# Row buffers for sixty tiles, a ring of 24, expert registers six tiles ahead, and twelve expert tiles placed inside the routing

## The edit

Tiles 0 to 59 get row buffers of their own (unused parts of the normed input), and the ring holds 24 rows, the added ones in a free part of the one-hot buffer. The expert numbers are loaded six at a time into two sets of registers, one set while the other is in use, in place of twelve at once. The loop over tiles 60 to 131 has three passes of 24. The first list's expert numbers and codes are computed ahead of most weight transposes, and all of these are done before the ranks of the third quarter. Tiles 0 to 11 are worked in groups of three between the steps of the routing of quarters three and four, on TensorE, ScalarE and VectorE alike; they use three PSUM banks in turn, and the later weight and match products use one bank in place of two.

```diff
@@ -48,21 +48,25 @@
 NTOK = B * T
 
 NT = (2 * NTOK + E * (SLOT - 1)) // SLOT
-UNROLL = 12
+UNROLL = 24
 GG = 3
-GSLOTS = 4
+GSLOTS = 8
 GBUF = GG * GSLOTS
 QA = 2
 NA = -(-(2 * QA * QB * T - E * (SLOT - 1)) // SLOT)
 NB = NT - NA
-UNROLLED = 4 * UNROLL
+NEARLY = 12
+UNROLLED = 60
+REGS = 6
 OUT_OF_LIST = 999.0
 OB = 8
 OG = 4
 ON_ACT = 16
 PER_Q = ON_ACT // OG
 BITS = 8
-assert NT % GG == 0 and UNROLL % GBUF == 0 and NT <= 256 and NA <= UNROLLED
+PASSES = (NT - REGS - UNROLLED) // UNROLL
+assert NT % GG == 0 and UNROLL == GBUF and NT <= 256 and NA <= UNROLLED <= B
+assert UNROLLED + PASSES * UNROLL == NT - REGS and UNROLLED % REGS == 0 and UNROLL % (2 * REGS) == 0
 
 
 def groups():
...
+        rows += [BIG[:, at + n * D:at + (n + 1) * D] for n in range(GBUF - len(rows))]
 
         RTh, RTl = (a[:, :, 0:4 * T].rearrange("p h (g t) -> p h g t", g=4) for a in (xh, xl))
         yh, yl = (a[:].rearrange("p w n -> p (w n)")[:, 0:HB * D].rearrange("p (b d) -> p b d", b=HB) for a in (wh, wl))
...
@@ -284,17 +289,25 @@
         PK = (P[4], P[7], P[7], P[7])
         PT = P[4]
         PRT = P[5]
-        XP = (P[0], P[1], P[2], P[3], P[6], P[7])
+        XP = (P[0], P[1], P[6], P[2], P[3], P[7])
         total_at, base_at, count_at, eid_at = P[2][:, 400:401], P[2][:, 402:403], P[2][:, 384:384 + E], P[2][0:1, 408:408 + NB]
 
 
         W1_AT, MATCH_AT = {}, {}
         at_ring = 2 * NHB
-        for part, q in ((range(0, 4), 0), (range(4, 7), 1), (range(7, E), 2), ((), 3)):
+        for part, q in ((range(0, 4), 0), (range(4, 5), 1), (range(5, E), 2), ((), 3)):
             for m in part:
                 W1_AT[m], at_ring = at_ring, at_ring + 1
             for a in range(PER_Q):
                 MATCH_AT[q, a], at_ring = at_ring, at_ring + 1
+
+        def ring_bank(at):
+
+            return PR[at % 2] if at < MATCH_AT[2, 0] else PR[0]
+
+        def ring_before(at):
+
+            return at - 1 if at <= MATCH_AT[2, 0] else at
 
 
         const_in = sem("const_in")
...
-            return XP[n % len(XP)]
+            return XP[n % 3] if n < NEARLY else XP[(n - NEARLY) % len(XP)]
 
         def row_of(n):
             return XN[:, n] if n < UNROLLED else rows[(n - UNROLLED) % GBUF]
...
-            regs = [pe.alloc_register(f"pe_expert{k}") for k in range(UNROLL)]
-
-            def expert(n, bank, stat, reg):
-                e = pe.snap(regs[reg], min_val=0, max_val=E - 1)
-                if not isinstance(n, int) or n >= len(XP):
+            regs = [[pe.alloc_register(f"pe_expert{k}_{j}") for j in range(REGS)] for k in range(2)]
+
+            def load_experts(block, at):
+
+                pe.load(regs[block % 2], eid[0:1, bass.ds(at, REGS)])
+
+            def expert(n, bank, stat, k):
+                e = pe.snap(regs[k // REGS % 2][k % REGS], min_val=0, max_val=E - 1)
+                if not isinstance(n, int) or n >= NEARLY + len(XP):
                     pe.wait_ge(esum_step, n - 5)
-                elif n == 4:
-                    pe.wait_ge(ring_read, MATCH_AT[NQ - 1, PER_Q - 1] + 1)
-                elif n == 5:
+                elif n == NEARLY + 5:
                     pe.wait_ge(idx_ready, 2)
+                elif 3 <= n < NEARLY + 3:
+                    pe.wait_ge(esum_step, n - 2)
                 nc.tensor.matmul(bank[:, :], stat, w1T[:, bass.ds(e * FF, FF)],
                                  start=True, stop=True).then_inc(expert_mm, 1)
 
             def expert_of(n):
 
-                if n % UNROLL == 0:
-                    last = min(n + UNROLL, NT)
-                    pe.load(regs[0:last - n], eid[0:1, n:last])
+                if n % REGS == 0 and n + REGS < NT:
+                    if n + 2 * REGS > NA:
+                        pe.wait_ge(eid_ready, 2)
+                    load_experts(n // REGS + 1, n + REGS)
                 g = next(i for i, (first, count) in enumerate(GROUPS) if first <= n < first + count)
                 pe.wait_ge(GT_ready, g + 1)
                 j = n - GROUPS[g][0]
...
@@ -904,34 +922,42 @@
             quarter_logits(3)
             ranks(1)
             totals(1, 2 * QA)
-            for m in range(0, 4):
+            for m in range(0, 2):
+                w1_transposes(m)
+            tile_base(1)
+            for m in range(2, 4):
                 w1_transposes(m)
             pe.wait_ge(match_ok, 1)
             bit_transposes(0)
             matches(0)
-            tile_base(1)
-            for m in range(4, 7):
-                w1_transposes(m)
+            w1_transposes(4)
             picks(0)
             pick_transposes(0)
+            tile_experts(1, NA)
             bit_transposes(1)
             matches(1)
-            tile_experts(1, NA)
             picks(1)
             pick_transposes(1)
-            for m in range(7, 10):
+            codes(1, P[4], HBA, 2 * QA, 0)
+            load_experts(0, 0)
+            for m in range(5, E):
                 w1_transposes(m)
-            codes(1, P[4], HBA, 2 * QA, 0)
-            for m in range(10, E):
-                w1_transposes(m)
 
 
             ranks(2)
+            pe.wait_ge(ring_read, W1_AT[E - 1] + 1)
+            transposes_of(0)
+            transposes_of(1)
+            for n in range(0, 3):
+                expert_of(n)
             bit_transposes(2)
             matches(2)
+            transposes_of(2)
             picks(2)
             pick_transposes(2)
             ranks(3)
+            for n in range(3, 6):
+                expert_of(n)
             bit_transposes(3)
             matches(3)
             pe.wait_ge(VT_ready, 6)
@@ -939,13 +965,17 @@
                 nc.tensor.matmul(count_at, spread(c, 128), samef[:, 0:E], start=(c == 0), stop=(c == NCHUNK - 1))
             totals(2, NCHUNK)
             tile_base(2)
+            transposes_of(3)
+            for n in range(6, 9):
+                expert_of(n)
             picks(3)
             pick_transposes(3)
             tile_experts(2, NB)
+            transposes_of(4)
+            for n in range(9, 12):
+                expert_of(n)
             codes(2, P[7], HBB, NCHUNK, 4 * QA)
-            pe.wait_ge(ring_read, W1_AT[E - 1] + 1)
-            transposes_of(0)
-            for n in range(UNROLLED):
+            for n in range(NEARLY, UNROLLED):
                 if n % GG == 0:
                     transposes_of(n // GG + 1)
                 expert_of(n)
@@ -962,18 +992,21 @@
                         mm = nc.tensor.transpose(PRT[:, k * T:(k + 1) * T],
                                                  L[0:T, b:b + HB].rearrange("p b e -> p (b e)"), ident[0:T, 0:T])
                     mm.then_inc(RT_mm, 1)
-            with pe.Fori(UNROLLED // UNROLL, NT // UNROLL) as i:
-                pe.load(regs, eid[0:1, bass.ds(i * UNROLL, UNROLL)])
-                for j in range(UNROLL // GG):
-                    g = i * (UNROLL // GG) + j
+            with pe.Fori(0, PASSES) as i:
+                for j in range(GSLOTS):
+                    n = i * UNROLL + (UNROLLED + j * GG)
+                    g = i * GSLOTS + (EARLY_GROUPS + j)
                     slot = (j + 1) % GSLOTS
-                    nth = i - UNROLLED // UNROLL + (j + 1) // GSLOTS
-                    g_transposes(g + 1, (gathered[slot], 16 * GG * (nth + 2)), rows[slot * GG:(slot + 1) * GG])
+
+                    g_transposes(g + 1, (gathered[slot], (i + (j + 1) // GSLOTS) * (16 * GG) + 32 * GG),
+                                 rows[slot * GG:(slot + 1) * GG])
+                    if j * GG % REGS == 0:
+                        load_experts(j * GG // REGS + 1, n + REGS)
                     pe.wait_ge(GT_ready, g + 1)
                     for k in range(GG):
-                        expert(i * UNROLL + j * GG + k, XP[(j * GG + k) % len(XP)],
-                               GTs[:, j % 2, k * SLOT:(k + 1) * SLOT], j * GG + k)
-            for n in range(NT // UNROLL * UNROLL, NT):
+                        at = j * GG + k
+                        expert(n + k, XP[at % len(XP)], GTs[:, (EARLY_GROUPS + j) % 2, k * SLOT:(k + 1) * SLOT], at)
+            for n in range(NT - REGS, NT):
                 g = next(i for i, (first, count) in enumerate(GROUPS) if first <= n < first + count)
                 if n == GROUPS[g][0]:
...
-                copy_w1T(m)
+            copy_w1T(4)
             copy_V(0)
             copy_bits(1)
             low_onehots(1)
             copy_V(1)
-            for m in range(7, E):
+            for m in range(5, E):
                 copy_w1T(m)
 
             def copy_GT(g, bank, done, count=GG):
...
+            code_OH(2)
+            copy_of(0)
+            copy_of(1)
             for b in mine[2 * per:3 * per]:
                 norm2(b)
-            code_OH(2)
+            for n in range(0, 3):
+                silu_of(n)
             copy_bits(2)
             low_onehots(2)
+            copy_of(2)
             copy_V(2)
             for b in mine[3 * per:4 * per]:
                 norm2(b)
             code_OH(3)
```

(94 more changed lines are left out.)

## What the kernel has to compute

```python
h = tok(x)                                    # window-3 convolution to 3*128 columns, gated scan over 123 steps
h = h + gelu(longconv(layernorm(h)) + h0*layernorm(h))
# third stage: x = layernorm(h) as 7872 tokens x 128, E = 16 experts, F = 512, two experts per token
gate_logits = x @ gate_weight.T
top_vals, top_idx = top_k(gate_logits, 2)
routing_w = softmax(top_vals)
mask = any(top_idx[:, :, None] == arange(E), axis=1)
hh = silu(einsum('td,efd->tef', x, w1))
h_sum = einsum('tef,te->ef', hh, mask)        # summed over the tokens of each expert
h_mean = h_sum / maximum(counts, 1)
y_mean = einsum('ef,edf->ed', h_mean, w2)
out = h + einsum('tk,tkd->td', routing_w, y_mean[top_idx])
```

## Where the time went without the edit

| | |
|---|---|
| median of 3 runs | 444.98 us (444.35 to 445.43) |
| profiled execution | 445.1 us, its span 443.4 us |
| PE busy | 380.8 us (86%) |
| DVE busy | 312.3 us (70%) |
| ACT busy | 224.7 us (51%) |
| POOL busy | 208.8 us (47%) |
| mean granted TensorE clock | 0.927 |

### Profiler output for the unedited kernel

The page is one execution under the profiler, slowest core; times in us unless marked ns, Lnnn a source line. Parts: engine busy times, 40 slices in busy tenths (PEclk is TensorE's granted clock), DMA queues, the critical chain, the costliest instruction groups (busy, mean ns, idle before and its releaser), DMA issues.

```text
span 443.4 us, 6863 instructions
## 1 busy us (share of the span) xinstructions
PE 380.8 (86%) x1911; PEld 262.9 (59%) x1912; DVE 312.3 (70%) x829; ACT 224.7 (51%) x415; POOL 208.8 (47%) x229
## 2 busy tenths in 40 slices
PE   8999999999849989977575698898889888888891
PEld 7888888888649979855343344444344443333471
DVE  3398878888866889886958258665665555656892
ACT  3433554545522336764763467666567666565210
POOL 2002111110250008997778778716777777771600
PEclk9999999999959989975965699999999999999997
DMA  6301835232113094331972111119312111110058
GB/s 169 111 1 44 218 96 137 70 114 82 54 48 91 1 255 127 98 87 69 351 217 64 53 53 44 53 21 365 101 53 54 53 53 51 50 53 6 1 140 225
DMA packets 52799, 43.62 MB, mean 98 GB/s; under 512 B 20470, under 2 KB 45764, under 8 KB 52516
## 3 DMA queue, kind: packets, MB, share of 16 engines
q1 hardware_dynamic: 48212, 34.11, 26.4%
q0 software_dynamic: 4416, 9.05, 7.3%
q10 hardware_dynamic: 144, 0.13, 0.1%
HBM read 34.86 MB, written 8.42 MB: 98 GB/s over the span
## 4 chain that ended last, share of the span: by engine, by line
PE 44%; issue 32%; DVE 10%; POOL 6%; ACT 4%; DVEq 1%; DMA 1%; POOLq 0%
PE P L888 21%; PE P L828 6%; POOL arena L580 4%; PE P L866 3%; PE P L665 3%; DVE BIG L1591 3%; DVE H L1703 2%; POOL rs L536 2%; PE P L988 2%; PE P L657 2%; PE P L747 1%; PE P L674 1%; PE P L640 1%; DVE arena L1569 1%; PE P L704 1%
## 5 line engine op out<-in xcount | busy, mean ns | idle before, releaser
L1591 DVE TENSOR_TENSOR BIG<-BIG,P 128x512 f32 x138 | 94.9, 688 | 64.1 <-ACT P L1195 43.6
L888 PE MATMUL P<-w1T,arena 128*128 x276 | 129.0, 603 | 6.8 <-DVE BIG L1591 3.3
L1195 ACT ACTIVATE P<-P 128x512 f32<-128x512 f32 x138 | 80.3, 582 | 45.8 <-PE P L888 45.8
L580 POOL DMA_INDIRECT arena<-table,arena x90 | 84.9, 943 | 37.8 <-issue 25.3
L888 PEld LDWEIGHTS P<-w1T,arena 128*128 128x128 f32 x276 | 49.4, 193 | 53.6 <-issue 53.5
L536 POOL TENSOR_TENSOR rs<-ve,mhalf 123x4 f32<-123x4 f32 x16 | 17.9, 1117 | 107.2 <-DVE ve L1265 107.2
L580 POOL DMA_INDIRECT XN<-table,arena x48 | 50.9, 1060 | 17.0 <-issue 14.3
L1029 ACT ACTIVATE arena<-P 128x492 f32<-128x492 f32 x48 | 27.8, 582 | 50.6 <-PE P L622 50.6
L622 PE MATMUL P<-xh,wh 128*128 128x498 f32 x144 | 42.2, 402 | 0.0
L622 PE MATMUL P<-xh,wl 128*128 128x498 f32 x144 | 40.5, 390 | 0.0
L622 PE MATMUL P<-xl,wh 128*128 128x498 f32 x144 | 40.4, 389 | 0.0
(11 more groups left out here) (235 smaller groups left out, 595.9 us busy)
## 6 DMA issues: line engine op xcount, KB each, us to landing
arena<-kpad SPq DMA_DIRECT2D x16, 492.0 KB, 4.0
XN<-in_L_ffn_w SPq DMA_DIRECT2D x1, 4096.0 KB
arena<-in_x SPq DMA_DIRECT2D x16, 224.0 KB
table<-XN SPq DMA_DIRECT2D x4, 896.0 KB
out<-H SPq DMA_DIRECT2D x8, 448.0 KB
BIG<-table SPq DMA_DIRECT2D x1, 2048.0 KB, 7.3
arena<-table,arena POOLq DMA_INDIRECT x90, 2.5
BIG<-table SPq DMA_DIRECT2D x1, 1024.0 KB, 8.1
```

The lines of the kernel that those rows point to most:

```text
L580: pool.indirect_dma_start(out=row_of(n), out_offset=None, in_=table[0:(QA * QB + 1) * TROW, :] if n < NA else table[:, :], in_offset=bass. ...
L888: nc.tensor.matmul(bank[:, :], stat, w1T[:, bass.ds(e * FF, FF)], start=True, stop=True).then_inc(expert_mm, 1)
L1195: nc.scalar.activation(bank[:, :], bank[:, :], ACT.Silu).then_inc(silu_done, 1)
L1591: v.tensor_tensor(at, at, bank[:, :], ALU.add).then_inc(esum_step, 1)
```

## Measured

Run time stayed within half a per cent, down by 0.39%.

The kernel takes 443.57 us, median of 42 runs (440.24 to 446.57), beside 445.42 us for the kernel before in the same measurement: ratio 0.9961, 95% interval 0.9947 to 0.9975. The forecast was 429 us, 423 to 439. The profiled span fell from 443.4 to 442.3 us.

A forecast was written before the change was run, and what follows sets the result against it. Gathers were taken as the bound: last gather near 397.6 - 12.5 - 1 = 384 us, plus 7 behind it, ends the loop near 391 instead of 407.6, 16 us earlier, giving 429 us, between 423 and 439.

The forecast's parts named there:

- the sum for TensorE: Tile loop on TensorE: tile 12 near 257 us, then 122, about 5 and a few us, ending at 387, about level with gathers.
- The bound of the kernel before: End of the tile loop: GpSimd's gathers bound it, with 12.5 us of waits for row buffers that the change takes away.
- The tail behind the last gather: From the last gather to the column sums: 10 us before, 7 expected with register loads a block ahead.
- The gathers' own numbers: GpSimd's gathers: 1.22 us from start to start without the 12.5 us of waits; the last starts near 384 instead of 397.6.
- The gain of about 1 us at the first gather: First gather: part of its 2.7 us wait for its list goes, as codes come ahead of most weight transposes; 1 us subtracted.
- The pace of the tiles after: TensorE's tiles from tile 12 on: 126 x 0.97 = 122 us, about 5 for mixing weights, a few for loads.
- The twelve tiles in the routing: Twelve tiles moved into the routing cost 20 us at the slow rate, half in idle time; tile 12 starts near 257.
- The rest of the routing: Routing apart from the twelve tiles: the prediction gave no term for it getting longer.
- the order of the weight transposes: Routing: first list's codes ahead of most weight transposes, counted only as shortening the first gather's 2.7 us wait.
- The way to the other side: Routing order, later second list and loads of six: tiles at 1.12 us from 275, loop end 416, kernel 453; slower: 0.07.

## Afterwards

### Why the prediction was wrong

The main cause: the tile loop of the changed kernel is bound by VectorE's chain of adds and register loads, not by the gathers. With VectorE's twelve register loads of the loop left out and nothing else, the changed kernel took 432.6 us in place of 443.6; with TensorE's twelve left out it took 443.1. The second cause is the routing: tile 12 was to start at 257 us and started at 268.1. These 11.1 us and the 8.1 that the tiles took over their sum behind it bring the end of the tiles from 387 us, where the sum for TensorE had it, to the measured 406.2.

**The bound of the kernel before: wrong.** The prediction took the gathers as the bound, since the last ones stand on the chain of waits and 12.5 us of waits for row buffers lie among them. The chain shows gathers only from 372.6 us on; from 292 to 372 it is TensorE with its stops at register loads. How much they held is in another view, TensorE's own waits from 260 us on, kernel before (us, times, longest):

```profile
PE P L866 <- issue: 9.5, 6, 2.0
PE P L888 <- DVE BIG L1591: 3.3, 2, 2.3
PE P L866 <- DMA arena<-table,arena: 3.1, 4, 1.2
```

TensorE stood 3.1 us for gathered rows in the whole loop. It began the products of tile 108 at 372.3 us; at the pace that it had, 13.4 us for twelve tiles, it would have reached tile 132 at 399.1 us had all rows been there, and it reached it at 399.5. So the two limits met at the end, and taking one away could gain little. The runs say the same: with all twelve tiles behind the routing, the small ring (48 own, 12 shared) took 448.0 us and the large one 445.4, though the last gather moved by 16 us. The tail behind the last gather, forecast at 7 us, was 10.0 us before, 10.1 with the small ring and 10.0 without VectorE's loads; no run showed less.

**The gathers' own numbers: nearly right.** The last was to start at 384 us and did at 387.5; the waits for buffers fell from 12.5 to 0.9 us. But 0.3 us stand between any two gathers (41.0 us in 135 of them), and this is part of each of the seven waits. Without them only 12.5 - 7 x 0.3 = 10.4 us were to be had, and the remaining 0.9 us in three are no waits at all. The gain of about 1 us at the first gather did not come (210.6 before, 211.2 after; some 0.5 us sooner if both are counted from GpSimd's first instruction of the third stage): GpSimd was at its norms until 211.1, and the list was ready by then.

**The pace of the tiles after: wrong, the largest single term.** The sum gave 126 tiles 122 us at TensorE's 0.97 us, 5 for the mixing weights and a few for loads, 130 in all up to 387, and never priced VectorE. From tile 12 to the column sums it was 138.1 us, 8.1 more. VectorE accounts for it: its first add of this stretch starts at 271.5 us. 126 adds at 0.90 us make 113.2 us to the end of the last; the mixing work and two loads among the first eighteen added 4.4, five loads in the unrolled part 0.84 each, the twelve loads of the loop with its turns 12.3 together, and other waits 0.7. That is 134.8 us and ends at 406.2, where the sums begin. One pass of 24 tiles took 26.2 us, where TensorE needs 8 x 2.91 = 23.3; before, 24 tiles took 26.8. Splitting the loads does little for VectorE: a load of six lengthens the gap between two adds by 0.93 us, and one of twelve by 2.2 to 2.7 with the loop's turn. Loading ahead was worth 2.7 us (448.1 without it, 445.4 with it), though TensorE's chain had seemed to offer 1.6 us per twelve tiles. The Trainium skill, "Perfetto Trace Analysis", section "Sequencer Loop", says that a sequencer pushes engine instructions into a queue but executes control instructions itself. That agrees with the trace: the load takes 1.41 us on VectorE's queue, and the next add starts 0.93 us late, though what is loaded is needed only six tiles later.

**The twelve tiles in the routing: wrong.** Half of their 20 us was to fall into idle time, and tile 12 to start at 257 us. It started at 268.1, and with the twelve tiles put back behind the routing at 267.2. That second execution ran 2.4 us ahead of the first before any edit acts, so the tiles inside the routing gained some 1.5 us. Up to tile 12 they cost 12.9 us, where 9 were forecast, and saved 14.4 behind the routing. The idle time of the routing is a chain of short steps that wait for each other. The tiles stand in the order of all three engines: TensorE and ScalarE waited for gathered rows until 225 us, then for the products at the low clock (granted clock 0.50 from 227 to 229 us), before the third quarter's match products could start at 232.3 in place of 220.6. Moving the first tiles behind those products brought them to 222.4 us, about 8 us sooner, but tile 12 hardly came sooner (0.2 us, counted from the common instruction), and the kernel took 444.0 us. Against the kernel without early tiles the whole change is about 1.8 us faster (443.6 and 445.4), with intervals that touch. The Trainium skill, "Perfetto Trace Analysis", section "Optimization Strategy", says that performance may be improved by interleaving regimes with different busiest engines; what these runs measured of it is those 1.8 us.

**The rest of the routing: left out of the sum.** With no early tile in it the routing still ended 5.9 us later than before. The prediction put two things at nothing. The first is the order of the weight transposes, seen only as help for the first list. Eleven of them (9.1 us) then stood between its codes and the ranks of the third quarter, which began at 219.7 in place of 215.4 us; 3.2 of these 4.3 us are the change's. Put back alone, the order gave the ranks a start 1.7 us sooner, tile 12 one only 0.7 sooner, and the same ratio, 0.996. About 1.6 us remain; in this place TensorE now also loads its first six registers (1.56 us of idle time), and in the kernel with registers twelve at once, which has no load there, the ranks came 2.1 us sooner than in the kernel with tiles behind the routing and loads of six.

The second is the PSUM bank that the match products of quarters three and four gave up to the early tiles (the weight transposes keep two). The products come in fours, and ScalarE must read one before its bank takes the next. Third quarter, kernel before, then the kernel with the tiles behind the routing:

```profile
220.57 0.43 PE L747 MATMUL P<-matchb,arena 32*123 32x512 bf16 x2 [0.35 <-ACT arena L1142]
221.78 1.26 PE L747 MATMUL P<-matchb,arena 32*123 32x512 bf16 x2 [0.78 <-ACT arena L1149]
```

```profile
221.99 0.42 PE L760 MATMUL P<-matchb,arena 32*123 32x512 bf16 x1 [0.35 <-ACT arena L1163]
223.19 0.42 PE L760 MATMUL P<-matchb,arena 32*123 32x512 bf16 x1 [0.78 <-ACT arena L1170]
224.39 0.68 PE L760 MATMUL P<-matchb,arena 32*123 32x512 bf16 x1 [0.78 <-ACT arena L1170]
225.85 0.68 PE L760 MATMUL P<-matchb,arena 32*123 32x512 bf16 x1 [0.78 <-ACT arena L1170]
```

From the first product to the end of the last they took 2.5 us before and 4.5 here, and the same again in the fourth quarter. All of it stands on the chain of waits, so the bank cost about 4 us. This is read from the traces; no run gave the second bank back. So the 11.1 us of tile 12 are 5.9 of a longer routing, about 4.1 that the twelve tiles cost over their forecast, and 1.1 by which the profiled execution was late before the change acts.

**The way to the other side** named two of the true mechanisms, tiles in the order of the routing engines and loads that still stop VectorE, and not the bank, but gave them sizes (20 us, 1.12 us per tile) as an extreme and 0.07 of the chances. The measured case is both at smaller size: tile 12 later than before by 4 to 5 us, and 1.09 us per tile in the loop.

What stays open: whether VectorE could take its expert numbers without these stops, and what the second bank would bring back in a kernel that VectorE no longer binds. With VectorE's loads left out TensorE binds: it took three tiles every 2.91 us, and from 260 us on its waits name no gather.

### What to carry to other kernels

Before a wait is priced as a gain, read how long the engine that consumes it really stood for it: here 12.5 us of waits on the producer were 3.1 us on the consumer. For each engine of a loop add up one pass from start to start, with its register loads and turns; 24 tiles took 26.8 us by TensorE with its stops before and 26.2 by VectorE after, so the next bound lay close behind the first, on an engine that was busy 70%. Work put into a chain of short dependent steps is not free because the engines there are idle: it stands in order on every engine that it touches. A PSUM bank that is taken from such a chain is not free either: here it cost about 2 us in each of two quarters. And before two profiles are compared by start times, take a point that no edit touches: here they differed there by up to 2.4 us.

### What the runs showed of the hardware that was not expected

- A load of six expert registers costs VectorE 0.93 us between two adds in the loop even when its values are needed six tiles later; twelve of them left out were worth 10.9 us. A load of twelve held its queue for 2.7 us (median), a load of six for 1.4. The same twelve left out on TensorE were worth nothing that can be measured (443.1 and 443.6 us).
- The early gathers landed late: the one that started at 217.8 us was followed by 7.2 us until its rows were there, beside a median of 2.5 us over all gathers of the kernel before, while the DMA engines also cleared the sums (360 to 420 GB/s in stretches of 2 us from 217 to 225 us).
